# A graph network on one core: table stores moved ahead in SyncE's order, and one PSUM bank copied out by ScalarE

**Profiler page.** How to read it: one execution, slowest core, us unless ns; L and a number is a source line. 1 busy time by engine, 2 the same in 40 slices (tenths; PEclk the granted TensorE clock), 3 DMA queues, 4 the chain that set the end, 5 groups by cost and what they waited for, 6 DMA issues and landing times. The chain is left out here.

```text
span 7371.0 us, 160410 instructions
## 1 busy us (share of the span) xinstructions
PE 6385.1 (87%) x50295; PEld 3581.2 (49%) x50295; DVE 6476.6 (88%) x9624; ACT 2938.6 (40%) x4203; POOL 5396.7 (73%) x5604
## 2 busy tenths in 40 slices
PE   2799999999799999999789999999967888888886
PEld 2355555555455555555455555555534444444444
DVE  4799999999599999999779999999977999999996
ACT  1243443334233433333333334333324554555553
POOL 3777777777677777777677777777757777777773
PEclk9899999999799999999889999999978999999996
DMA  9244444444244444444324444444423444444442
GB/s 363 73 121 120 119 121 118 119 111 116 58 118 115 115 118 119 112 115 119 95 74 116 120 116 118 120 120 113 117 72 111 133 131 129 135 130 134 131 136 91
DMA packets 1184318, 886.83 MB, mean 120 GB/s; under 512 B 804099, under 2 KB 956742, under 8 KB 1183878
## 3 DMA queue, kind: packets, MB, share of 16 engines
q1 hardware_dynamic: 749878, 384.15, 18.8%
q0 software_dynamic: 179824, 190.12, 12.4%
q10 hardware_dynamic: 254304, 308.44, 11.9%
HBM read 507.75 MB, written 374.35 MB: 120 GB/s over the span
## 5 line engine op out<-in xcount | busy, mean ns | idle before, releaser
L718 POOL DMA_INDIRECT G<-table,idx x5200 | 4978.7, 957 | 1657.4 <-issue 1599.3
L1076 PE MATMUL psN<-oh,pieces 128*64 128x512 bf16 x37632 | 4336.8, 388 | 164.2 <-DVE big L1583 164.2
L1395 DVE TENSOR_SCALAR oh<-away 128x1026 bf16<-128x1026 int16 (+1 forms) x5961 | 3318.7, 619 | 116.3 <-PE psB L1076 19.3
L1076 PEld LDWEIGHTS psN<-oh,pieces 128*64 128x64 bf16 x37632 | 2126.5, 111 | 2127.5 <-DVE oh L1395 192.3
L860 ACT ACTIVATE psN<-pre 128x512 f32<-128x512 f32 x588 | 353.8, 602 | 2748.8 <-DVE pre L1436 2623.1
L1442 DVE TENSOR_TENSOR_SCAN sT<-keep,sT,psN 128x512 f32<-128x512 uint8 x588 | 747.7, 1272 | 57.2 <-ACT psN L860 54.1
L1427 DVE TENSOR_TENSOR_SCAN afill<-keep,afill,psV 128x512 f32<-128x512 uint8 x588 | 748.0, 1272 | 53.6 <-PE psV L1099 48.7
L848 ACT ACTIVATE oh<-apart 128x1026 bf16<-128x1026 bf16 x613 | 650.7, 1062 | 249.7 <-PE psB L1076 146.4
L844 ACT ACTIVATE apart<-away,lane_minus 128x1026 bf16<-128x1026 int16 x613 | 696.2, 1136 | 89.2 <-DVE away L1387 85.0
L1107 PE MATMUL psB<-At,wc 32*128 32x512 f32 x984 | 364.9, 689 | 271.9 <-DMA At<-attr 151.0
L1085 PE MATMUL psS<-ident,sT 128*128 128x128 f32 x2364 | 416.4, 302 | 123.3 <-DVE sT L1442 123.3
(11 more groups left out here) (155 smaller groups left out, 4051.4 us busy)
## 6 DMA issues: line engine op xcount, KB each, us to landing
V<-start_rows SPq DMA_DIRECT2D x1176, 128.0 KB
sums<-So ACTq DMA_DIRECT2D x1176, 128.0 KB
numden<-So ACTq DMA_DIRECT2D x392, 256.0 KB
G<-table,idx POOLq DMA_INDIRECT x5200
near<-layer_rows SPq DMA_DIRECT2D x103, 513.0 KB
start_rows<-So SPq DMA_DIRECT2D x32, 1617.0 KB, 14.0
keep<-keep_d SPq DMA_DIRECT2D x264, 192.0 KB
maxima<-big ACTq DMA_DIRECT2D x196, 256.0 KB
```

The lines of the kernel that those rows point to most:

```text
L718: pool.indirect_dma_start(out=G[:, g, k, h, :], out_offset=None, in_=table, in_offset=bass.IndirectOffsetOnAxis(ap=idx[:, q, c + 2 * k + h ...
L1076: ins = pe.matmul(bank[D * h:D * h + D, :], pieces[:, a, s, :], oh[:, n, h, 0:UE], start=(bank is psD and a == 0 and s == 0), stop=False, ...
L1395: ts(hot_rows(oh_at(q, a), late), away_rows(q, late), float(a), None, ALU.is_equal).then_inc(oh_ready, 1)
```

**Starting point.**

| what | value |
|---|---|
| time, median of 3 | 7390.29 us |
| the profiled execution: its time, its span | 7372.85 us, 7371.0 us |
| TensorE busy | 6385.1 us (87%) |
| VectorE busy | 6476.6 us (88%) |
| ScalarE busy | 2938.6 us (40%) |
| GpSimd busy | 5396.7 us (73%) |
| one fetch on GpSimd (L718), x5200 | 957 ns, 0.30 us between two |
| one ScalarE copy of a 128x512 bank (L977) | 593 ns |
| one clear: size, issue to landing | 1617 KB, 13.9 us |
| one table store | 128 KB |

**Reference program.**

```python
for l in range(3):                                   # layers
    m = relu(concat([x[dst], x[src], edge_attr]) @ msg_w[l] + msg_b[l])
    agg = segment_sum(m, dst)
    x = relu(concat([x, agg]) @ upd_w[l] + upd_b[l])
...
msg = relu(x[src]) + EPS                             # softmax round
logits = msg * t
e = exp(logits - segment_max(logits, dst)[dst])
agg = segment_sum(msg * e / segment_sum(e, dst)[dst], dst)
x = x + relu((agg + x) @ W1 + b1) @ W2 + b2
```

**Modification.** The table stores stand behind clears 12 to 20, one or two behind each, where they stood one each behind clears 15 to 27. In the softmax round ScalarE copies the dense unit's messages from psD to the SBUF tile m behind its logits; VectorE takes the weighted messages from m, and TensorE's first picks of a lap wait for that copy.

```diff
-FIRST_STORE = 15
+STORES = {12: (0,), 13: (1, 2), 14: (3,), 15: (4, 5), 16: (6,), 17: (7, 8), 18: (9,), 19: (10, 11), 20: (12,)}
...
+        message_kept = sem("message_kept")
...
             for q in range(EARLY_CLEARS, CLEARS):
                 clear(q)
-                if FIRST_STORE <= q < FIRST_STORE + NG:
-                    sp.wait_ge(ab_ready, q - FIRST_STORE + 1)
-                    store_table(q - FIRST_STORE)
+                for g in STORES.get(q, ()):
+                    sp.wait_ge(ab_ready, g + 1)
+                    store_table(g)
...
                 nc.scalar.activation(psL[:, :], message_bank(j)[:, :], ACT.Copy, scale=t_col[:, 0:1]).then_inc(logit_ready, 1)
+                if dense(j):
+                    act.wait_ge(weighted_ready, freed(v, LAP))
+                    nc.scalar.activation(m[:, 0, :], psD[:, :], ACT.Copy).then_inc(message_kept, 1)
...
             def picks(i, j):
                 q, x = j // LAP, j % LAP
                 if x == 0:
-                    pe.wait_ge(weighted_ready, freed(i * TURN + j, 1))
-                    pe.wait_ge(logit_ready, freed(i * TURN + j, 1))
+                    pe.wait_ge(message_kept, i * LAPS + (q + CREDIT))
...
                 dve.wait_ge(exp_ready, done(v))
-                tt(weighted(r), rise, message_bank(j)[:, :], ALU.mult).then_inc(weighted_ready, 1)
+                if dense(j):
+                    dve.wait_ge(message_kept, i * LAPS + (j // LAP + 1 + CREDIT))
+                message = m[:, 0, :] if dense(j) else message_bank(j)[:, :]
+                tt(weighted(r), rise, message, ALU.mult).then_inc(weighted_ready, 1)
```

More of the change, by code:

```diff
@@ L806, in _ @@
         def _(act):
-            for s in (m_ready, so_ready, oh_act, logit_ready, pen_ready, bend_ready, exp_ready):
+            for s in (m_ready, so_ready, oh_act, logit_ready, pen_ready, bend_ready, exp_ready, message_kept):
                 act.sem_inc(s, CREDIT)
```

**Outcome.** Run time stayed within half a per cent, up by 0.26%.

The changed kernel takes 7408.93 us (median of 10 runs, 7403.61 to 7418.45), the kernel before 7389.92 us (10 runs): the ratio is 1.0026, 95% interval 1.0017 to 1.0036. It is 19 us slower where 35 us less were forecast.

What follows compares the result with a forecast made beforehand. VectorE, busy 1431.61 of 1550 us, was taken to pace the softmax round, and GpSimd's chain the start. 7390.3 - 28.5 (stores) - 7 (early picks) = 7354.8 us; predicted 7355, 8 times in 10 between 7338 and 7370.

Steps and rivals of the forecast that it cites:

- The stores, 28.5 us: Program start: last table store issued 29.6 us earlier, less 1 us for landing behind clears, gains 28.5 us at the end.
- the 119.6 I had worked out: Program start: forecast issue time in us of the last table store, now behind clear 20, with seven more stores ahead.
- The early picks, 7 us to gain: Softmax round: TensorE's first picks stop waiting for the picked unit's bank; only VectorE's one-hot waits come back, counted 7 us.
- 17.0 us of waits for one-hot slots: Softmax round: VectorE's own waits, claimed to be the only time that can come back, 7.1 us of it one outlier.
- TensorE's 158.3 us of idleness: Softmax round: TensorE's loss to the picked unit's bank, claimed not to set the pace because VectorE does.
- the outlier: Softmax round: one single wait of 7.1 us within VectorE's 17.0 us of waits for one-hot slots.
- The rival, ScalarE's copy: Softmax round: copy delays VectorE 0.6 us in 32 laps (19 us), stalled fetches eat 28.5 us: 7410 us; slower: 0.02.

**Why the prediction was wrong.**

The main cause of the loss: the early start of the picks (TensorE's matmuls that gather the dense unit's rows, dealt out over the six units of a lap; the first unit is the one behind the dense one) moved TensorE's half clock (the 1.2 GHz level) from the first unit's picks of each lap, where it was hidden, to the second unit's, where nothing hides it. The granted clock there, 0.97 to 1.00 before, was 0.76 after, averaged over all laps; its 66 picks went from 7.3 to 7.5 us to some 9.0; and VectorE's waits for ScalarE's exponentials rose from 8.6 to 51.6 us between 5550 and 7150 us. With TensorE's idle stretches filled by matmuls of zero weights, which add zero to the sums, and nothing else of the change undone, the clock there is 1.00 in all laps, those waits are 15.1 us, and the ratio to the kernel before goes from 1.0026 to 0.9963.

- **The stores, 28.5 us: right.** GpSimd's chain at the start sets when the rounds begin. The last store was issued at 123.70 us in place of 149.17, GpSimd's first fetch came at 132.58 in place of 161.26, and the first start rows were turned 27.95 us sooner. With the stores moved and nothing else changed, the ratio to the kernel before was 0.9966, or 25 us (interval 15 to 35). The last store itself was 4 us later than the 119.6 I had worked out, but landed sooner behind its issue, in 8.9 us in place of 12.1.
- **The early picks, 7 us to gain: the step that failed.** I argued that VectorE sets the pace, so that only its own 17.0 us of waits for one-hot slots could change, and those for the better; the measured term is a loss of some 44 us. What failed is a cost that I put at nothing: I took TensorE's 158.3 us of idleness for slack that could be given back in any place. It could not. Before, TensorE idled 5.7 us in one piece, its clock fell, and the first unit's picks ran at half clock for part of their length (0.74 granted over all): 9.86 us in place of 7.32. They ended at 6896.8 with the output transposes, when VectorE had just freed the bank of the next fetched unit, so the slow stretch cost nothing. After, TensorE was through with the first unit early, but had to wait for the same release, which VectorE reached 10.8 us after the dense unit's weighted messages in the laps compared, before as after: 3.98 us idle. Between 5550 and 7150 us its waits in front of the fetched units' transposes rose from 34.2 to 139.3 us. The slow stretch that follows starts at the release. From the start of the fetched unit's transposes to that of the output transposes it took 10.07 us (6920.60 to 6930.67) where it had taken 7.78 (6896.63 to 6904.41).
- **The 7 us themselves did not come either.** The row of 17.0 us held 9.3 at the entry of the round, which the changed kernel has as well (9.9), and in the laps VectorE's idle time in front of the one-hot rows was 11.2 us before and 12.3 after. The rest, once the outlier was taken off, did not shrink when the picks came earlier.
- **Why a TensorE that is late holds VectorE back.** At full clock TensorE then needs 7.8 us a unit for picks and transposes, VectorE 8.8 and 7.8 in the lap shown, so of the 2.3 us only about one is caught up by the fifth unit. The output transposes release ScalarE's copies, its exponentials stand behind those in its order, and VectorE waits for an exponential in the fifth unit: 1.59 us in place of 0.43 in one lap compared, and 1.5 to 1.8 us more from the fourth unit to the fifth, averaged over all laps. 32 laps at 1.7 us are the 54.8 us by which the softmax round grew, and 49.7 of them are this wait (15.9 us before, 65.6 after, over the whole round).
- **The rival, ScalarE's copy: refuted.** I named 0.6 us of extra work on ScalarE a lap as the strongest way to slower, with the gain at the start eaten up by stalled fetches, and gave 7410 us for both. That this is the measured time within 2 us is chance: the gain at the start came (25 us), and with the copy kept and only the picks' old wait back, the kernel had the ratio 0.9965, as the moved stores alone had 0.9966. The copy does fall into idle time, as forecast.
- **That idleness before the second unit is the trigger, not the new order.** With matmuls of zero weights sized to TensorE's three gaps (4, 10 and, in front of the second unit, 14), one program had both cases side by side: a lap in which 0.84 us of idleness remained ran the second unit's picks in 7.32 us, and the lap before it, in which 3.91 us remained, in 9.52. Over all laps these picks took 7.3 us in the one kind and 8.9 in the other. Twelve more matmuls in the latter laps took them to 7.3 us, and the ratio from 0.9981 to 0.9963. Filling the gap in front of the second unit alone, without the two shorter ones, gave 0.9972. The section "HAM oscillation — how this bites in real kernels" of "TensorE: Matmul & The Clock Gate" in the Trainium skill describes this: pauses between bursts of matmuls drop the array to half rate, and each burst then begins slow. The trace agrees with it: 3.98 us of idleness, then a granted clock of 0.77 over the next 10.1 us.
- **The sum.** By time it is -25 us for the stores and +44 us for the softmax round, +19 together; the 44 is the difference of two ratios. The profiled executions differ by 37.9 us: -27.9 at the start, +54.8 in the softmax round, +8.7 in the layer rounds (5123.4 to 5132.1 us from first to last start-row scan), and 2.3 between and behind the rounds. The layer rounds' code is unchanged, and over the eight kernels profiled here they took between 5115.8 and 5132.1 us, so the 8.7 can't be told from scatter.

What stays open: why, with all gaps filled, the first laps of a turn still take 0.5 us more than before (52.4 to 51.9) and the round 9.2 us more (1714.7 to 1705.5), although the second unit's picks are at full clock in every lap; why the half clock went back to the first unit's picks with one gap filled; and whether an early start without the fills could be arranged so that TensorE isn't idle in front of the second unit. None of these was tried.

**What to carry to other kernels.**

An engine's idle time is not worth the same in every place. Before a wait is shortened on an engine that isn't the bottleneck, look up which sync point it meets next: if that point doesn't move, the idleness only moves to just in front of it, and on TensorE the slow clock that follows a pause moves along, from work that had slack to work that has none. Read the granted clock stretch by stretch around the change, before and after; an average over the round (0.93 in both kernels here) can't show it, because the half clock didn't grow, it moved.

**What the runs showed of the hardware.**

- Matmuls of 64 columns of weights with 512 columns of data took 111 ns each when they alternated between the two halves of the output's partitions (66 in 7.32 us) and 222 ns each when all went into one half (30 in 6.66 us), at a granted clock of 1.00 in both.
- Matmuls whose weights are all zero kept the clock up: with them in all the gaps the granted clock was 1.00 in the second unit's picks of every lap, and 0.76 on average without.
- VectorE lost 2.4 us on average, and at most 2.6, where it crossed its loop's end in the kernel before (34.1 us in 14 crossings). In the kernel with three gaps filled, TensorE was left idle for 3.9 us in a lap with such a crossing and for 0.8 us in the next, with a granted clock of 0.72 and 1.00 behind.
